# Attention and experts on one core: where the chosen experts' rows are loaded, which bank the gelu writes, and the order of the first loads and copies

## The chip, the cores and the metric

One core of one Trainium2 chip. The metric is device microseconds (us) of one execution. Engines are named PE (TensorE), ACT (ScalarE), DVE (VectorE), POOL (GpSimd) and SP (SyncE, which here only issues DMAs).

## The reference

For x of shape 4 x 512 x 128 (2048 tokens of 128 numbers), all in float32:

```python
xn = layernorm(x)
kv = (xn @ w_kv_down) @ w_kv_up          # k and v: 16 heads of 64
q  = xn @ w_q
att = softmax(causal(q k^T / 8))         # per batch and head, 512 x 512
attn_out = (att @ v) @ w_out
top1 = argmax(xn @ Wg.T)                 # one of 8 experts a token
xhat = layernorm(xn)
expert_out = sum_e (top1 == e) * (gelu((xhat*s_e + b_e) @ W1_e + b1_e) @ W2_e + b2_e)   # 32 hidden units an expert
result = x + attn_out + expert_out
```

## The kernel before

**Units.** The 16 heads are taken as 8 pairs, so there are 32 units of one pair and one batch (`UNITS`), in rounds of 8. Loop variable `u` counts units. Each engine has its own program, written out in order by hand, and the engines meet only at semaphores; nothing reorders the work. In `step(u)` PE computes the scores of unit u in three sets (`scores_of`), the products of unit u-2 with the values (`pv`), the next unit's queries, values and keys (`project_q`, `project_v`, `project_k`), and turns the probabilities of unit u-1 (`turn`, line 886, five parts `m` = 0 to 4). DVE takes the row minima (line 644), ACT the exponentials (line 431), POOL multiplies the probabilities by the reciprocals of their sums (`normalise`, line 339), which `turn` waits for by `g_n`. A float32 matrix product is made of three products of rounded parts: a high part is written by ACT (QH, KH, xh, lines 412, 416, 403) and the low part, the rest, by DVE (QL, KL, xl, lines 630, 634, 598).

**Start.** SP issues the four loads of x (line 241), four small row loads, w1 and the rest of the weights; ACT issues w_kv_down, the first columns of w_kv_up and w_q (lines 373 to 377). DVE takes batch 0's statistics, then batch 1's, the inverse root (`newton`), normalises batch 0 (line 578), takes batch 2's statistics, makes the low parts, batch 3's statistics, QL of unit 0, then aggregates batches 1 to 3 (line 560), `newton(1)`, raises `v_rn`, makes KL of unit 0, copies `cols8` and starts unit 0's minima. POOL waits for `v_rn`, normalises the 12 tiles of batches 1 to 3 (line 328) and only then begins `normalise`. PE folds the first key and value weights (`fold(0)`, line 800), turns batch 0 (`turn_inputs`, line 805), projects, and then `columns()` (line 811) turns the small rows, which needs all five loads of `d_small`, w1 among them. Between scores set 1 and set 2 of unit 0, PE turns batch 1, for which it needs `g_xn` from POOL.

**End.** The output is 40 blocks (`output_block`, lines 1039, 1040, 1045; 3 products each): for each of 4 batches, 8 of attention pairs and 2 of experts. Each block needs a high part by ACT (`split_high`, line 459) and a low part by DVE (`split_low`, line 753) or, for every fourth, POOL (line 368), in a ring of 6 buffers. The experts' hidden values are 8 products (`hidden`, line 1004, float32, n = 0 to 7 in the order batch 0 group 0, batch 0 group 1, batch 1 group 0, ...); ACT takes gelu into `gT` in SBUF (line 529), and DVE multiplies by `chosen` (line 771), which holds 1 where the token chose the expert. `chosen` is loaded by 32 broadcasting DMAs from `picks_dram` (line 290): batch 0's eight into PR, the other 24 into PT, after `s_y` says that the last `pv` (line 895) has read PT. `hidden` uses three PSUM banks, so n=3 to n=7 stand inside the output loop; a block's expert part waits for its product. DVE's order there is `keep` of the last unit (line 668, after the last `pv`), then for n = 0 to 7: product n, low part of block n+4. SP last issued a DMA for w_out at unit 24 or 25 (line 277) and is then idle until `s_t` of the last units.

The functions that the change and the prediction touch:

Of the kernel before, what the change touches and what calls it, by code (L numbers as in the profile page):

```python
# [22 lines left out]
P = 128  # L23
# [4 lines left out]
def attention_and_experts(nc, x, w_kv_down, w_kv_up, w_q, w_out, wg, ln_scale, ln_bias, w1, b1, w2, b2, out):  # L28
# [16 lines left out]
    with ExitStack() as ctx:  # L45
# [6 lines left out]
        def sem(name):  # L52
# [59 lines left out]
        chosen = [PR[1][1][:, 0:G * T].rearrange("p (g t) -> p g t", g=G), PT[0][:, 0:G, :], PT[0][:, G:2 * G, :],  # L112
                  PT[1][:, 0:G, :]]
# [11 lines left out]
        gT = w_free[:, 0:G * TOK].rearrange("p (g t) -> p g t", g=G)  # L125
# [103 lines left out]
        def source(n):  # L229
            b, r = n // BLOCKS, n % BLOCKS  # L230
            c = slice(b * T, (b + 1) * T)
            return yT[:, r, c] if r < PAIRS else gT[:, r - PAIRS, c]
# [6 lines left out]
        def _(sp):  # L239
            for b in range(B):  # L240
                sp.dma_start(x_sb[:, b * TT:(b + 1) * TT, :], x_v[:, b * TT:(b + 1) * TT, :]).then_inc(d_x[b], 16)
# [3 lines left out]
            sp.dma_start(b1_rows[:], b1.rearrange("(g e) h -> g (e h)", g=G)).then_inc(d_small, 16)  # L245
            sp.dma_start(w1_sb, w1.rearrange("e d h -> d e h")).then_inc(d_small, 16)
# [32 lines left out]

            sp.wait_ge(s_t, 5 * (UNITS - 1))  # L280
            for b in range(B):
                sp.dma_start(x_again[b].rearrange("p (t c) -> p t c", c=C), x_v[:, b * TT:(b + 1) * TT, :]).then_inc(d_xa[b], 16)
            for b in range(B):
                if b == 0:
                    sp.wait_ge(s_t, 5 * UNITS)
                if b == 1:
                    sp.wait_ge(s_y, UNITS)
                for e in range(E):
                    g, p = e // (E // G), e % (E // G) * HID
                    sp.dma_start(chosen[b][p:p + HID, g, :],  # L290
                                 picks_dram[e:e + 1, b * T:(b + 1) * T].to_broadcast([HID, T])).then_inc(d_chosen[b], 16)
# [79 lines left out]
        def _(act):  # L371
# [5 lines left out]
            act.dma_start(wq_raw[:, 0:2 * P], w_q[:, 0:2 * P]).then_inc(d_wq[0], 16)  # L377
            act.wait_ge(p_wdT, 1)
# [107 lines left out]
            def step(u, k, scores=True, turns=True, more=True):  # L486
                kp = (k - 1) % ROUND
                if scores:
                    for h in range(2):
                        exps(u, k, 0, h)  # L490
                    between(u)
                    if u < 2:
                        high_queries_of(u + 1, 1 - k % 2)
                    for h in range(2):
                        exps(u, k, 1, h)
                if more and u >= 2:
                    high_queries_of(u + 1, 1 - k % 2)
# [7 lines left out]
                if more:  # L505
                    values(u + 1, (k + 1) % ROUND)
                    high_keys(u + 1, 1 - k % 2)
# [5 lines left out]
            high_queries_of(0, 0)  # L513
            rsqrt(1)
            high_keys(0, 0)
# [10 lines left out]
            for n in range(G * B):  # L526
                b, g = n // G, n % G
                act.wait_ge(p_hid, n + 1)
                nc.scalar.activation(gT[:, g, b * T:(b + 1) * T], hbank[n % 3][:], ACT.Gelu,
# [14 lines left out]
        def _(dve):  # L544
# [54 lines left out]

            dve.wait_ge(d_x[0], 16)  # L600
# [3 lines left out]
            dve.wait_ge(d_x[1], 16)  # L604
            statistics(0, x_sb, range(TT, 2 * TT))
            newton(0)
            normal(0, xn, x_sb, range(TT)).then_inc(v_xn, 1)
            dve.wait_ge(d_x[2], 16)
            statistics(0, x_sb, range(2 * TT, 3 * TT))
            low_queries(0)  # L610
            low_inputs(0)
            low_folded(0)
            dve.wait_ge(d_x[3], 16)
# [13 lines left out]

            def low_queries_of(u, i):
                dve.wait_ge(a_q, u + 1)
                nc.vector.tensor_tensor(QL[i][:], bx[:], QH[i][:].bitcast(F32), ALU.subtract).then_inc(v_q, 1)  # L630

            def low_keys(u, i):
                dve.wait_ge(a_k, u + 1)
                nc.vector.tensor_tensor(KL[i][:], bx[:], KH[i][:].bitcast(F32), ALU.subtract).then_inc(v_k, 1)  # L634
# [100 lines left out]
            low_queries_of(0, 0)  # L735
# [5 lines left out]
            low_keys(0, 0)  # L741
# [24 lines left out]
            for n in range(G * B):  # L766
# [3 lines left out]
                c = gT[:, g, b * T:(b + 1) * T]  # L770
# [331 lines left out]
```

## Time and profile before

| | us |
|---|---|
| median of 3 runs | 377.11 (376.52 to 377.49) |
| the profiled execution | 377.1 |
| its span in the trace | 375.4 |
| PE busy | 356.0 (95%) |
| DVE busy | 311.8 (83%) |
| POOL busy | 300.0 (80%) |
| ACT busy | 266.0 (71%) |

The span is that of the instructions; 1.7 us of the execution lie around it. Busy shares are averages over the start, the 32 units and the output, which have different limits. The chain of work that ended last is followed back from the last instruction to whatever released each step.

### The profile page before, as it was taken

The numbers are of one execution on the slowest core, as the hardware profiler recorded it, in microseconds if no ns is written. First come the engines' busy times: TensorE is split into PE (matmuls) and PEld (weight loads), VectorE is DVE, ScalarE is ACT, GpSimd is POOL, SyncE is SP. The second block draws the span as 40 slices with busy tenths as digits, with TensorE's granted clock in tenths as the row PEclk, the third lists the DMA queues.
The fourth block names the chain that finished last, engine by engine and source line by source line (L and its number), as shares of the span: only waits on it lengthen the run. The fifth ranks groups of instructions, "written<-read, shape, count | busy, mean of one in ns | idle before, by whom it ended". The sixth has DMA issues, their size and how long they took to land.

```text
span 375.4 us, 7503 instructions
## 1 busy us (share of the span) xinstructions
PE 356.0 (95%) x2532; PEld 264.3 (70%) x2532; DVE 311.8 (83%) x1038; ACT 266.0 (71%) x790; POOL 300.0 (80%) x299
## 2 busy tenths in 40 slices
PE   3878999999999999999999999999999999988995
PEld 2657777777777777777777777777777777644673
DVE  4766888988887888999999999999998889557983
ACT  2367777766677677777777777777777888656780
POOL 2299999888888899899999999999999999612441
PEclk9999999999999999999999999999999999999999
DMA  8200000001000000210000000300000000442001
GB/s 232 85 0 3 0 2 1 2 31 56 2 10 7 2 0 3 43 64 2 1 3 0 2 3 28 114 1 3 0 2 2 0 3 0 144 117 76 30 29 56
DMA packets 15177, 10.85 MB, mean 29 GB/s; under 512 B 4194, under 2 KB 12940, under 8 KB 15116
## 3 DMA queue, kind: packets, MB, share of 16 engines
q1 hardware_dynamic: 14564, 9.92, 9.2%
q10 hardware_dynamic: 576, 0.46, 0.4%
q8 instruction: 20, 0.33, 0.3%
q14 instruction: 17, 0.14, 0.1%
HBM read 6.84 MB, written 1.18 MB: 21 GB/s over the span
## 4 chain that ended last, share of the span: by engine, by line
PE 86%; DVE 4%; ACT 3%; SPq 3%; DMA 2%; issue 1%; ACTq 0%; DVEq 0%
PE s L878 19%; PE by L895 19%; PE pt L886 14%; PE bx L849 8%; PE bx L855 7%; PE by L864 6%; PE by L886 4%; SPq L290 3%; PE pt L1039 2%; PE pt L1045 2%; PE pt L1040 2%; DMA yT<-in_L_attn_w_kv_up_dram 1%; ACT PR L431 1%; PE bx L800 1%; PE bx L817 1%; DVE s L644 1%
## 5 line engine op out<-in xcount | busy, mean ns | idle before, releaser
L339 POOL TENSOR_SCALAR PR<-PR,rden 128x512 f32<-128x512 f32 (+3 forms) x256 | 273.6, 1090 | 24.1 <-DVE rden L656 24.1
L431 ACT ACTIVATE PR<-s,mn 128x512 f32<-128x512 f32 (+3 forms) x256 | 131.9, 527 | 57.9 <-DVE mn L644 57.9
L644 DVE CUSTOM_DVE_ANT_0 s<-s,pos_qk 128x512 f32<-128x512 f32 (+3 forms) x256 | 117.6, 522 | 1.2 <-PE s L878 1.0
L895 PE MATMUL by<-PT,VS 128*64 128x256 f32 (+3 forms) x512 | 76.0, 439 | 0.3 <-issue 0.3
L886 PE MATMUL pt<-ident,PR 128*128 128x128 f32 x512 | 66.5, 273 | 0.3 <-DVE PT L662 0.3
L886 PEld LDWEIGHTS pt<-ident,PR 128*128 128x128 f32 x512 | 59.5, 140 | 9.7 <-issue 1.1
L895 PEld LDWEIGHTS by<-PT,VS 128*64 128x64 f32 x512 | 34.3, 136 | 39.4 <-issue 33.2
L431 ACT ACTIVATION_READ_ACCUMULATOR PR<-s,mn 128x1 f32 x256 | 52.3, 204 | 0.0
L878 PE MATMUL s<-KH,QH 64*128 64x512 f32 (+3 forms) x256 | 47.0, 364 | 2.3 <-ACT KH L416 2.3
L440 ACT ACTIVATE PT<-pt 128x512 f32<-128x512 f32 (+2 forms) x96 | 40.5, 457 | 9.7 <-PE pt L886 9.7
L662 DVE COPY PT<-pt 128x512 f32<-128x512 f32 (+2 forms) x96 | 45.6, 503 | 1.2 <-PE pt L886 1.2
L878 PE MATMUL s<-KL,QH 64*128 64x512 f32 (+3 forms) x256 | 42.6, 329 | 0.0
L878 PE MATMUL s<-KH,QL 64*128 64x512 f32 (+3 forms) x256 | 42.1, 326 | 0.0
L634 DVE TENSOR_TENSOR KL<-bx,KH 128x512 fp32r<-128x512 f32 x32 | 22.1, 691 | 19.3 <-ACT KH L416 19.1
L644 DVE DVE_READ_ACCUMULATOR2_ANT mn<- 128x1 f32 x256 | 36.6, 143 | 0.0
L630 DVE TENSOR_TENSOR QL<-bx,QH 128x512 fp32r<-128x512 f32 x32 | 22.1, 692 | 16.9 <-ACT QH L412 16.9
L878 PEld LDWEIGHTS s<-KH,QH 64*128 64x128 f32 x256 | 24.5, 188 | 14.6 <-issue 9.8
L864 PE MATMUL by<-w_v,xh 128*128 128x256 f32 x128 | 27.5, 307 | 1.0 <-DVE xl L598 1.0
L878 PEld LDWEIGHTS s<-KL,QH 64*128 64x128 f32 x256 | 24.8, 191 | 2.7 <-DVE KL L634 1.5
L878 PEld LDWEIGHTS s<-KH,QL 64*128 64x128 f32 x256 | 24.9, 191 | 1.6
L668 DVE COPY yT<-by 128x512 f32<-128x512 f32 x32 | 21.7, 677 | 5.2 <-PE by L895 5.0
L849 PE MATMUL bx<-xh,w_qk 128*128 128x512 f32 x64 | 24.8, 471 | 0.8 <-ACT xh L403 0.8
(176 smaller groups left out, 528.7 us busy)
## 6 DMA issues: line engine op xcount, KB each, us to landing
w_qk<-w_later SPq DMA_DIRECT2D x6, 256.0 KB, 2.3
PT<-picks_dram SPq DMA_DIRECT2D x24, 64.0 KB, 2.1
yT<-in_L_attn_x_dram SPq DMA_DIRECT2D x4, 256.0 KB, 4.7
PR<-in_L_attn_x_dram SPq DMA_DIRECT2D x4, 256.0 KB, 4.2
yT<-in_L_attn_w_kv_up_dram SPq DMA_DIRECT2D x2, 384.0 KB, 5.3
w_v<-w_later SPq DMA_DIRECT2D x3, 256.0 KB, 2.5
out_dram<-VS SPq DMA_DIRECT2D x3, 256.0 KB, 2.3
w_later<-in_L_attn_w_out_dram SPq DMA_DIRECT2D x1, 512.0 KB
```

The lines of the kernel that those rows point to most:

```text
L339: last = nc.gpsimd.tensor_scalar(rows, rows, rden[i][:, col:col + 1], None, ALU.mult)
L431: last = nc.scalar.activation(PR[i][h][:, ROWS[j]:ROWS[j] + w], src[:, c0:c0 + w], ACT.Exp, scale=-1.0, bias=mn[i][:, col:col + 1], accum_ ...
L440: last = nc.scalar.activation(PT[h][:, 0:j + 1, j * P:(j + 1) * P], src[:, c0:c0 + (j + 1) * P].rearrange("p (t c) -> p t c", c=P), ACT.Copy)
L630: nc.vector.tensor_tensor(QL[i][:], bx[:], QH[i][:].bitcast(F32), ALU.subtract).then_inc(v_q, 1)
L644: last = nc.vector.tensor_tensor_reduce(out=src[:, c0:c0 + w], in0=src[:, c0:c0 + w], in1=pos_qk[:, 512 - w:512], scale=1.0, scalar=3.0e38 ...
L662: last = nc.vector.tensor_copy(PT[h][:, 0:j + 1, j * P:(j + 1) * P], src[:, c0:c0 + (j + 1) * P].rearrange("p (t c) -> p t c", c=P))
L849: last = mm(bx[:], w_qk[:, k % 2, w, :], xx[:, c], start=n == 0, stop=n == 2)
L855: last = mm(bx[:], w_qk[:, k % 2, w, :], xx[:, c], start=n == 0, stop=n == 2)
L864: last = mm(by[:, 2 * P * t:2 * P * (t + 1)].rearrange("p (q c) -> p q c", q=2), xx[:, c], w_v[:, :, w, :], start=n == 0, stop=n == 2)
L878: last = mm(pair[h][:, c0:c0 + w], q[i][own, j * P:(j + 1) * P], kk[i][own, 0:w], start=t == 0, stop=t == 2)
L886: last = nc.tensor.transpose(dst[:, c0 + t * P:c0 + (t + 1) * P], PR[i][h][:, ROWS[j] + t * P:ROWS[j] + (t + 1) * P], ident[:])
L895: last = mm(by[h * DH:(h + 1) * DH, j * P:T], VS[s][:, j, i * P + h * DH:i * P + (h + 1) * DH], PT[h][:, j, j * P:T], start=j == 0, stop=j ...
```

## The change

- The load of `chosen` goes into the buffer that the product is written to (`gated`, columns 512 to 4607 of the `w_later` area, in place of `gT`). All but batch 3's first group are issued right behind w_out's load (28 DMAs); the last 4, whose place is under w_out, wait for `v_w`.
- Gelu is written back to its PSUM bank, and DVE reads it there. `hidden` has five banks: n=0 to 4 stand ahead of the last `pv`, n=5 to 7 in the output loop.
- At the start, x of batches 1 to 3 is loaded from ACT's queue behind its other loads; SP holds w1 and all behind it until batch 3's x is there. PE makes 10 identity transposes, the turn of w_kv_down, 10 more, later 5 and 4 (`spin`), into an unused bank. DVE takes the statistics of batches 1 to 3 later, and makes QL and KL of unit 0 ahead of the aggregates. Each tile of batch 0 is signalled by itself. ACT makes the high keys and queries of units 0 and 1 earlier.

```diff
@@ -109,8 +109,6 @@
         by_expert = xhat[0:E, :, :].rearrange("e t c -> e (t c)")
-        chosen = [PR[1][1][:, 0:G * T].rearrange("p (g t) -> p g t", g=G), PT[0][:, 0:G, :], PT[0][:, G:2 * G, :],
-                  PT[1][:, 0:G, :]]
         logits_dram = nc.dram_tensor("logits_dram", [E, TOK], F32).ap()
@@ -122,7 +120,10 @@
-        gT = w_free[:, 0:G * TOK].rearrange("p (g t) -> p g t", g=G)
+        def gated(g, b):
+            c = T + (g * B + B - 1 - b) * T
+            return w_free[:, c:c + T]
@@ -229,7 +230,7 @@
             c = slice(b * T, (b + 1) * T)
-            return yT[:, r, c] if r < PAIRS else gT[:, r - PAIRS, c]
+            return yT[:, r, c] if r < PAIRS else gated(r - PAIRS, b)
@@ -237,12 +238,12 @@
         def _(sp):
-            for b in range(B):
-                sp.dma_start(x_sb[:, b * TT:(b + 1) * TT, :], x_v[:, b * TT:(b + 1) * TT, :]).then_inc(d_x[b], 16)
+            sp.dma_start(x_sb[:, 0:TT, :], x_v[:, 0:TT, :]).then_inc(d_x[0], 16)
             sp.dma_start(rows8[:, 0, :], wg).then_inc(d_small, 16)
...
             sp.dma_start(b1_rows[:], b1.rearrange("(g e) h -> g (e h)", g=G)).then_inc(d_small, 16)
+            sp.wait_ge(d_x[B - 1], 16)
             sp.dma_start(w1_sb, w1.rearrange("e d h -> d e h")).then_inc(d_small, 16)
@@ -277,18 +278,23 @@
+            def choices(b, g):
+                for p in range(E // G):
+                    e = g * (E // G) + p
+                    sp.dma_start(gated(g, b)[p * HID:(p + 1) * HID, :],
+                                 picks_dram[e:e + 1, b * T:(b + 1) * T].to_broadcast([HID, T])).then_inc(d_chosen[b], 16)
+            for b in range(B):
+                for g in range(G):
+                    if (b, g) != (B - 1, 0):
+                        choices(b, g)
             sp.wait_ge(s_t, 5 * (UNITS - 1))
...
                 sp.dma_start(x_again[b].rearrange("p (t c) -> p t c", c=C), x_v[:, b * TT:(b + 1) * TT, :]).then_inc(d_xa[b], 16)
-            for b in range(B):
-                if b == 0:
-                    sp.wait_ge(s_t, 5 * UNITS)
-                if b == 1:
-                    sp.wait_ge(s_y, UNITS)
-                for e in range(E):
-                    g, p = e // (E // G), e % (E // G) * HID
-                    sp.dma_start(chosen[b][p:p + HID, g, :],
-                                 picks_dram[e:e + 1, b * T:(b + 1) * T].to_broadcast([HID, T])).then_inc(d_chosen[b], 16)
+            sp.wait_ge(v_w, 1)
+            choices(B - 1, 0)
             for n, (b, t0, t1, _) in enumerate(PARTS):
@@ -375,6 +381,8 @@
             act.dma_start(wq_raw[:, 0:2 * P], w_q[:, 0:2 * P]).then_inc(d_wq[0], 16)
+            for b in range(1, B):
+                act.dma_start(x_sb[:, b * TT:(b + 1) * TT, :], x_v[:, b * TT:(b + 1) * TT, :]).then_inc(d_x[b], 16)
             act.wait_ge(p_wdT, 1)
@@ -488,11 +496,13 @@
                         exps(u, k, 0, h)
-                    between(u)
                     if u < 2:
                         high_queries_of(u + 1, 1 - k % 2)
+                    between(u)
                     for h in range(2):
                         exps(u, k, 1, h)
+                    if u == 0:
+                        high_keys(u + 1, 1 - k % 2)
                 if more and u >= 2:
@@ -504,15 +514,16 @@
                     values(u + 1, (k + 1) % ROUND)
-                    high_keys(u + 1, 1 - k % 2)
+                    if u > 0:
+                        high_keys(u + 1, 1 - k % 2)
                 if turns:
...
             high_queries_of(0, 0)
+            high_keys(0, 0)
             rsqrt(1)
-            high_keys(0, 0)
             values(0, 0)
@@ -526,7 +537,7 @@
                 act.wait_ge(p_hid, n + 1)
-                nc.scalar.activation(gT[:, g, b * T:(b + 1) * T], hbank[n % 3][:], ACT.Gelu,
+                nc.scalar.activation(tb[n % 5][:], tb[n % 5][:], ACT.Gelu,
                                      bias=bias_h[:, g:g + 1]).then_inc(a_hid, 1)
@@ -597,19 +608,29 @@
+            def low_queries_of(u, i):
+                dve.wait_ge(a_q, u + 1)
+                nc.vector.tensor_tensor(QL[i][:], bx[:], QH[i][:].bitcast(F32), ALU.subtract).then_inc(v_q, 1)
+            def low_keys(u, i):
+                dve.wait_ge(a_k, u + 1)
+                nc.vector.tensor_tensor(KL[i][:], bx[:], KH[i][:].bitcast(F32), ALU.subtract).then_inc(v_k, 1)
             dve.wait_ge(d_x[0], 16)
...
             variance(0)
-            dve.wait_ge(d_x[1], 16)
-            statistics(0, x_sb, range(TT, 2 * TT))
             newton(0)
-            normal(0, xn, x_sb, range(TT)).then_inc(v_xn, 1)
-            dve.wait_ge(d_x[2], 16)
-            statistics(0, x_sb, range(2 * TT, 3 * TT))
+            for t in range(TT):
+                normal(0, xn, x_sb, (t,)).then_inc(v_xn, 1)
             low_queries(0)
...
             low_folded(0)
+            dve.wait_ge(d_x[1], 16)
+            statistics(0, x_sb, range(TT, 2 * TT))
+            low_queries_of(0, 0)
+            dve.wait_ge(d_x[2], 16)
+            statistics(0, x_sb, range(2 * TT, 3 * TT))
             dve.wait_ge(d_x[3], 16)
@@ -624,14 +645,6 @@
                 nc.vector.tensor_tensor(pick[:], pick[:], tops[1], ALU.is_ge).then_inc(v_pick, 1)
-            def low_queries_of(u, i):
-                dve.wait_ge(a_q, u + 1)
-                nc.vector.tensor_tensor(QL[i][:], bx[:], QH[i][:].bitcast(F32), ALU.subtract).then_inc(v_q, 1)
-            def low_keys(u, i):
-                dve.wait_ge(a_k, u + 1)
-                nc.vector.tensor_tensor(KL[i][:], bx[:], KH[i][:].bitcast(F32), ALU.subtract).then_inc(v_k, 1)
@@ -732,13 +745,12 @@
-            low_queries_of(0, 0)
+            low_keys(0, 0)
             ordered(last)
...
             dve.sem_inc(v_rn, 1)
-            low_keys(0, 0)
             dve.wait_ge(p_rows, 1)
@@ -767,8 +779,7 @@
                 dve.wait_ge(a_hid, n + 1)
-                c = gT[:, g, b * T:(b + 1) * T]
-                nc.vector.tensor_tensor(c, chosen[b][:, g, :], c, ALU.mult).then_inc(v_gm, 1)
+                nc.vector.tensor_tensor(gated(g, b), tb[n % 5][:], gated(g, b), ALU.mult).then_inc(v_gm, 1)
                 split_low(n + 4)
@@ -788,9 +799,16 @@
             mm = nc.tensor.matmul
+            def spin(n):
+                for m in range(n):
+                    nc.tensor.transpose(sbank[1][1][:, m % TT * P:(m % TT + 1) * P], ident[:], ident[:])
             pe.wait_ge(g_const, 1)
+            spin(10)
             pe.wait_ge(d_wd, 16)
             nc.tensor.transpose(by[:, 0:P], wd, ident[:]).then_inc(p_wdT, 1)
+            spin(10)
             pe.wait_ge(a_wdT, 1)
@@ -802,6 +820,8 @@
                 for j in range(TT):
+                    if b == 0:
+                        pe.wait_ge(v_xn, j + 1)
                     last = nc.tensor.transpose(tbank[b][:, j * P:(j + 1) * P], xn[:, b * TT + j, :], ident[:])
@@ -980,8 +1000,8 @@
             fold(0)
-            pe.wait_ge(v_xn, 1)
             turn_inputs(0)
+            spin(5)
             pe.wait_ge(v_fold, 1)
@@ -990,6 +1010,7 @@
             columns()
+            spin(4)
             for u in range(UNITS):
@@ -999,9 +1020,9 @@
                 b, g = n // G, n % G
-                if n >= 3:
-                    pe.wait_ge(a_hid, n - 2)
-                mm(hbank[n % 3][:], w1s[:].rearrange("p e h -> p (e h)")[:, g * P:(g + 1) * P],
+                if n >= 5:
+                    pe.wait_ge(v_gm, n - 4)
+                mm(tb[n % 5][:], w1s[:].rearrange("p e h -> p (e h)")[:, g * P:(g + 1) * P],
                    xhatT[:, b * T:(b + 1) * T], start=True, stop=True).then_inc(p_hid, 1)
@@ -1019,8 +1040,10 @@
             hidden(1)
+            hidden(2)
             pe.wait_ge(a_xhatT, 4)
-            hidden(2)
+            hidden(3)
+            hidden(4)
@@ -1047,6 +1070,8 @@
                     pe.wait_ge(v_n, UNITS)
+                if b == 1:
+                    pe.wait_ge(v_gm, G * B)
                 if b >= 2:
@@ -1066,8 +1091,8 @@
             for n in range(G * B):
-                if n >= 3:
-                    hidden(n)
+                if 5 <= n + 3 < G * B:
+                    hidden(n + 3)
                 output_block(n + EARLY)
```

## Rows read from the trace of the kernel before

**Rows 1.** The chain of waits of the whole span, share by engine.

```profile
PE 86%; DVE 4%; ACT 3%; SPq 3%; DMA 2%; issue 1%; ACTq 0%; DVEq 0%
```

**Rows 2.** Busy by engine from 328.5 to 349.1 us: PE, PEld, DVE, ACT, POOL, clock, DMA.

```profile
328.50:349.10 20.60, 17.02 (x63) 9.28 (x64) 13.50 (x18) 13.03 (x23) 4.31 (x3) 1.00 0.33 88
```

**Rows 3.** The chain in order of time at the end: start, us, what.

```profile
325.38 0.86 PE s L1004 x2
...
328.50 2.33 PE by L895 x16
...
341.41 2.14 DMA PT<-picks_dram
...
348.90 0.50 PE pt L1045
...
350.11 0.23 PE pt L1039
...
351.51 0.44 PE by L1056 x4
...
352.64 0.43 PE pt L1032
```

**Rows 4.** The timeline at the end: start, duration, engine, line, operation, count, idle before.

```profile
327.74 1.28 ACT L529 ACT_TABLE_LOAD   x1
...
330.84 10.99 SPq L290 DMA_DIRECT2D PT<-picks_dram  x24
330.85 0.69 DVE L668 COPY yT<-by 128x512 f32<-128x512 f32 x1 [3.96 <-PE by L895]
...
334.19 0.69 ACT L529 ACTIVATE w_later<-s,bias_h 128x512 f32<-128x512 f32 x1 [2.80 <-PE s L1004]
...
344.36 1.65 POOL L368 TENSOR_TENSOR KL<-yT,KH 128x512 fp32r<-128x512 f32 x1 [7.61 <-ACT KH L459]
344.70 0.62 ACT L459 ACTIVATE xl<-yT 128x512 fp32r<-128x512 f32 x1
344.78 1.77 DVE L771 TENSOR_TENSOR w_later<-PT,w_later 128x512 f32<-128x512 f32 x1
```

**Rows 5.** The timeline at the start, in the same columns.

```profile
1.22 0.30 POOL L311 TENSOR_SCALAR_AFFINE_SELECT ident<-ident 128x128 f32<-128x128 f32 x1 [0.23 <-POOL ident L310]
...
2.37 0.52 ACTq L377 DMA_DIRECT2D yT<-in_L_attn_w_q_dram  x1
...
4.38 0.87 DVE L555 BATCH_NORM_STATS2 stats<-yT 128x6 f32<-128x128 f32 x4 [4.38 <-DMA yT<-in_L_attn_x_dram]
...
6.87 2.04 PE L800 MATMUL pt<-yT 128*128 128x256 f32 x4 [2.30 <-DMA yT<-in_L_attn_w_kv_up_dram]
...
8.71 1.06 PE L805 MATMUL pt<-ident,yT 128*128 128x128 f32 x4
...
9.81 0.60 ACT L403 ACTIVATE xh<-pt 128x512 fp32r<-128x512 f32 x1
...
12.83 0.69 DVE L630 TENSOR_TENSOR QL<-bx,QH 128x512 fp32r<-128x512 f32 x1 [0.26 <-ACT QH L412]
...
15.16 0.48 PE L811 MATMUL pt<-ident,rows 8*128 8x8 f32 x3
...
16.00 0.69 DVE L634 TENSOR_TENSOR KL<-bx,KH 128x512 fp32r<-128x512 f32 x1
```

**Rows 6.** The times from issue to landing of the four loads of x.

```profile
DMA to landing us min/median/max: 3.6/4.7/5.9
```

**Rows 7.** The timeline of POOL from 16.1 us, and its first operation of unit 1.

```profile
16.11 4.67 POOL L328 TENSOR_SCALAR yT<-yT,mv,nrm 128x128 f32<-128x128 f32 x6 [13.12 <-DVEq L740]
...
33.90 1.57 POOL L339 TENSOR_SCALAR PR<-PR,rden 128x512 f32<-128x512 f32 x1
```

**Rows 8.** PE's last turn of unit 0, in the timeline.

```profile
35.56 0.63 PE L886 MATMUL by<-ident,PR 128*128 128x128 f32 x4
```

**Rows 9.** PE busy, granted clock, DMA share, GB/s from 26.8 to 30.0 us.

```profile
26.80:30.00 3.20, 3.20 (x18) 0.50 0.00 0
```

## The prediction

> **What bounds the kernel now.** I read the chain of waits first: 86% of the span is PE's own work one behind the other, so what can be won lies where PE waits, at the two ends [rows 1]. The view by stretches shows the end: from 328.5 to 349.1 us PE is busy 17.0 of 20.6 us by modelled ends, while DMAs are busy a third of the time [rows 2]. The chain in order of time says why: the last product with the values is over at 330.83, and then the chain leaves PE for 24 issues on SP, which take 10.99 us, a landing of 2.14 us, and DVE's catching up, until PE resumes at 348.90 [rows 3, 4]. At the start I read the timeline: PE has nothing until 6.87, when w_kv_up has landed [rows 5]. From 16.11 POOL has no idle time: 12 tiles of normalising, then unit 0's probabilities, whose last are over at 33.90, when unit 1's first begins [rows 7]. PE turns unit 0's last part at 35.56, so it can come at most 1.66 us earlier before it meets POOL [rows 7, 8].
>
> **The end.** PE's work from 328.50 to the end of the first block after 348.90 (block 13, 349.13) is by rows: the last product with the values 2.33; twelve blocks (2 to 13) of three products at 0.23, so 0.70 a block, 8.40; five hidden products, two instructions and 0.86 each, 4.30; one mask product 0.43 [rows 3]. Sum 15.46. The stretch took 20.63, so 5.2 us are waiting; that is the most this part can give back. Behind it the chain is PE's products and rows (0.44 a batch) to the end [rows 3], and there I change nothing.
>
> What replaces the wait. The 28 loads that can go early start behind w_out's, whose queue position is at the 25th unit; at the spacing of the 24 (10.99 / 24 = 0.46) they hold SP for 12.8 us, with nothing behind them until the last units, 50 us or more later, so I cost them at zero; if a compute engine slowed under them, the price would be some part of these 12.8 us. The last 4 take 1.8 us and the landing 2.1, behind `v_w` and the four loads of x; they are wanted last of all. So `d_chosen` has no part in the chain any more.
>
> What is late next. Two more hidden products (3 and 4) stand ahead of the last product with the values: 1.72 us of PE, so that one ends at 332.55 and DVE's copy of it (0.69) at 333.25 [rows 4]. Behind this copy stand, in DVE's order, all 8 products with the choice and the low parts. I take 0.69 for a product from PSUM, by the copy from PSUM, and the same for a low part. For n = 0 to 7 DVE then has two operations a turn, 1.35 us, less where POOL takes the low part (blocks 7 and 11): low part of block 4 at 334.6, of 5 at 335.9, of 6 at 337.3, of 8 at 339.3, of 9 at 340.7, of 10 at 342.0, of 12 at 343.4. PE by its own sum: block 2 and 3 to 333.95, hidden 5 and block 4 to 335.5, hidden 6 and block 5 to 337.1, hidden 7 and block 6 to 338.65, block 7 339.35, mask and block 8 340.5, block 9 341.2, block 10 at 342.2, block 12 at 343.6. So DVE and PE run side by side and waits of 0.1 to 0.3 us are left. ACT has gelu 0.69 and a high part 0.62 a turn, 1.31, and starts at 329.0 behind its table load, so it is ahead [rows 4]. Gelu into PSUM is not in the trace; by the nearest rows it is between 0.62 and 0.69, and hidden either way.
>
> A risk is visible: a product with two operands in SBUF that met POOL's subtraction took 1.77 in place of 0.69, 1.08 more [rows 4]. The new product has one operand in PSUM, but two low parts will still fall under POOL's two operations. I take half a price, 0.5 us. The end is then worth 5.2 - 0.5 = 4.7 us; bounds 2.5 (every POOL operation stalls DVE in full, twice 1.08, and 0.5 of waits) and 5.2.
>
> The Trainium skill (SBUF — State Buffer, section Who interferes with whom) says that a VectorE instruction with two SBUF inputs contends with a GpSimd instruction that reads SBUF and one with at most one SBUF input does not. The 1.77 agrees with its first half; by its second half the eight new products never pay, and the sum would stay at 4.7, with the low parts alone exposed.
>
> **The start.** Loads: ACT's three further issues at 0.52 end at 2.89 + 1.56 = 4.45; ACT's next work is the copy of w_kv_down's turn, for the fold, and the fold stands behind the spins (below) anyway, so nothing is lost there [rows 5]. If it came late, the price would be these 1.56 at most. x of batch 0 took 3.6 us to land [rows 6]; alone on its queue, but still beside ACT's queue, I take 4.2 for 4.38, bounds 3.6 and 4.4. w_kv_up's first columns no longer share with three more loads of x and land before the spins end.
>
> Spins: a turn of four took 1.06 us at the start, 0.265 each, 0.22 in a row when loads overlap; 20 of them are 4.4 us from 1.52, when the identity is written [rows 5]. With w_kv_down's turn between, `fold(0)` starts at 6.1 to 6.4, not at 6.87. If PE's clock is up by then, its 2.04 become about 1.0. That the durations at the start are those of the low level shows by comparison: the records say a granted clock of 0.5, 1.2 GHz, only from 26.8 to 30.0, after a time in which PE had little to do, and PE's 3.2 us there would have been 1.6 at 2.4 GHz [rows 9]. I take a fold that ends at 7.3 (bounds 7.2 and 8.4; 8.91 before).
>
> Then DVE is the limit. Its normalised tiles are ready at 8.1 (the statistics of batch 1 no longer stand ahead of `newton`), and each is turned at once. xh is copied 8.35 to 8.95 (9.81 before). Behind it DVE has xl 0.69, two folded low parts 0.8, the statistics of batch 1 0.87, and QL starts at 11.3, not 12.83: 1.5 us gained [rows 5]. But now the statistics of batches 2 and 3 (1.74) and KL (0.69) stand between QL and the aggregates, where before the aggregate followed at once. So `v_rn` comes 1.74 + 0.69 - 1.5 = 0.9 us later, and POOL starts at 17.0. PE turns batch 1 behind POOL's fourth tile, at 17.0 + 3.1 = 20.1, so PE stands idle for some 4 us after unit 0's second set, and its clock may be low again behind that. Unit 0's first minimum no longer has KL between `v_rn` and itself: 0.9 - 0.7, within 0.3 us of before.
>
> What the start gives is then set by POOL: its last operation of unit 0 ends at 34.8, so PE's turn comes from 35.56 to 34.8, 0.8 us earlier [rows 7, 8]. The earlier keys and queries on ACT, the per-tile signals and QL ahead are what lets PE arrive there in time: the low stretch of 26.8 to 30.0 costs 1.6 now, and in the new order falls earlier, where PE waits anyway. I cost them at nothing beyond the 0.8. The 5 and 4 spins stand in PE's waits for xh (0.6) and for KH (0.6); without this cover they would cost 0.5 to 1.1 and 0.4 to 1.0. From unit 2 on PE is the chain and POOL has room again. Bounds of the start: a gain of 1.9 (x of batch 0 at 3.6, POOL at 16.0) and a loss of 0.5 (fold at 8.4, everything in DVE 1 us later than I took).
>
> **Sum.** The profiled execution took 377.1, as the median (377.11), its span 375.4 with 1.7 around it. 377.1 - 4.7 - 0.8 = 371.6.
>
> **Rivals.**
> 1. DVE binds in the output loop: behind the later copy at 333.25 its 14 operations at 0.69 take 9.7 us; if three or four of them pay 1.08, block 13 comes at 346 to 347, and the end gives 2.3 to 3. For it: DVE was busy 13.5 of the 20.6 us [rows 2] and idle just where it is idle again, before the copy. Against it: the new product has one SBUF operand. 373.6.
> 2. The start gives more: POOL isn't met because x lands at 3.6 and DVE has less idle time than I took; 2 us in place of 0.8. 370.3. Against it: DVE has one operation more before `v_rn` than it had.
> 3. The start gives nothing or loses 0.5: the clock rises only behind the fold, DVE is 1 us later, POOL begins at 18. 372.6. The Trainium skill (TensorE: Matmul & The Clock Gate, section What's actually happening) has the clock rise behind sustained work at a point that varies from run to run; the same four turns at 1.06 us at 8.71 and 0.63 at 35.56 agree with two levels [rows 5, 8]. By it this rival and the forecast would differ from run to run of one kernel.
> 4. Slower than before: SP now holds w1 until the last x is there. The four loads took 3.6 to 5.9 us [rows 6]; batch 3's, issued near 4, may be there at 10, and w1, as slow, at 16, while `columns()` (at 15.16 before) is wanted at 13 and unit 0's scores stand behind it. Each us beyond POOL's start (17) is a us of the whole; slower than before decides beyond 17 + 5.5 = 22.5, where w1 at 24 would give 378.6. Against it: nothing else is loading then.
> 5. That the change doesn't do what it says: the early loads would wait for something late. SP's queue has nothing between w_out and the end, so the chance is nil.
>
> **How the numbers follow.** Forecast 0.55 (its own range 370.6 to 372.6), rival 1 0.17, rival 2 0.13, rival 3 0.11, rival 4 0.04. 371.6 is the likeliest's. The range takes in rivals 1 to 3 and the bounds near them: 369.6 to 374.0. A measurement tells about 0.3%, 1.1 us, from no change: faster 0.94, within 0.02, slower 0.04.
>
> **What would show it.** In the changed profile: SP's 28 issues near 240 to 252 us and no wait of DVE for a DMA at the end (end right); the last product with the values ending some 1.7 us later against the last turns, and block 13 near 344 less the start's gain; if DVE shows operations over 1 us there, rival 1. POOL's first tile near 17, its first operation of unit 1 near 34.8, and PE's turn of unit 0 directly behind it (start right); POOL at 16 or below, rival 2. Wrong altogether if PE's chain in the units differs from before by more than the start gives.

## The result

The changed kernel took 372.15 us (median of 4 runs, 372.08 to 373.05), the kernel before 376.81 (376.32 to 377.49): ratio 0.9882, 95% interval 0.9867 to 0.9898, so 4.4 us faster by the ratio (the medians lie 4.7 apart). I had forecast 371.6 from 377.1, 5.5 us. The profiled execution of the changed kernel took 373.05 with a span of 371.3; its other three took 372.1 to 372.2. It is the one with the longest stretch of low clock, which matters below.

First the end, in the chain of waits of the changed kernel in order of time (start, us, what), against [rows 3]:

```profile
331.02 2.33 PE by L915 x16
...
333.98 0.68 DVE w_later L782
...
341.26 1.10 DVE KL L765
...
344.16 1.73 DVE QL L765
345.89 0.04 issue
345.93 0.51 PE pt L1068
...
347.84 0.44 PE by L1081 x4
```

SP has left the chain. Batch 0's output rows begin at 347.84, not at 351.51, though the last product with the values began 2.5 us later, at 331.02 against 328.50: two hidden products (1.72) stand ahead of it and the start is 0.8 late. Between the two DVE leads. The timeline (start, duration, engine, line) says why it is so close:

```profile
241.79 13.10 SPq L285 DMA_DIRECT2D w_later<-picks_dram  x28
...
321.66 1.78 SPq L285 DMA_DIRECT2D w_later<-picks_dram  x4
...
330.99 0.66 ACT L540 ACTIVATE bx<-bx,bias_h 128x512 f32<-128x512 f32 x1
...
333.38 0.69 DVE L681 COPY yT<-by 128x512 f32<-128x512 f32 x1 [5.68 <-PE by L915]
...
333.98 0.68 DVE L782 TENSOR_TENSOR w_later<-s,w_later 128x512 f32<-128x512 f32 x1
...
340.29 1.52 POOL L374 TENSOR_TENSOR KL<-yT,KH 128x512 fp32r<-128x512 f32 x1 [5.62 <-ACT KH L467]
340.58 0.68 DVE L782 TENSOR_TENSOR w_later<-s,w_later 128x512 f32<-128x512 f32 x1
...
341.18 1.18 DVE L765 TENSOR_TENSOR KL<-yT,KH 128x512 fp32r<-128x512 f32 x1
...
343.60 1.73 POOL L374 TENSOR_TENSOR QL<-yT,QH 128x512 fp32r<-128x512 f32 x1 [1.79 <-ACT QH L467]
344.08 1.79 DVE L765 TENSOR_TENSOR QL<-yT,QH 128x512 fp32r<-128x512 f32 x1
```

The early loads hold SP for 13.10 us from 241.79, and DVE waits for no DMA any more. It is idle for 5.68 us ahead of the copy and then works without a pause. The eight products with the choice (line 782) all took the same, from the view of that line (duration in ns: least, median, most):

```profile
L782 DVE TENSOR_TENSOR w_later<-s,w_later x6: 677/680/682, 334.0 to 340.6; 128x512 f32<-128x512 f32 x6
L782 DVE TENSOR_TENSOR w_later<-bx,w_later x2: 677/678/680, 336.4 to 342.3; 128x512 f32<-128x512 f32 x2
```

Two of the eight ran while POOL did: the one at 333.98 beside a low part of POOL from 333.37 to 334.66, and the one at 340.58 beside POOL's of 340.29. The low part of DVE at 341.18, with both operands in SBUF, met the same POOL operation and took 1.18.

Then the start, the timeline against [rows 5, 7, 8]:

```profile
4.06 0.87 DVE L566 BATCH_NORM_STATS2 stats<-yT 128x6 f32<-128x128 f32 x4 [4.06 <-DMA yT<-in_L_attn_x_dram]
...
5.84 1.03 PE L818 MATMUL pt<-yT 128*128 128x256 f32 x4
...
11.07 0.67 DVE L613 TENSOR_TENSOR QL<-bx,QH 128x512 fp32r<-128x512 f32 x1
...
13.43 0.69 DVE L617 TENSOR_TENSOR KL<-bx,KH 128x512 fp32r<-128x512 f32 x1
...
16.71 3.90 POOL L334 TENSOR_SCALAR yT<-yT,mv,nrm 128x128 f32<-128x128 f32 x5 [13.72 <-DVEq L753]
...
19.89 0.48 PE L825 MATMUL pt<-ident,yT 128*128 128x128 f32 x1 [3.50 <-POOL yT L334]
```

x is there 0.3 us earlier, QL begins 1.8 and KL 2.6 us earlier, and POOL, which all of batches 1 to 3 wait for, is 0.6 us later. PE stands idle for 3.50 us ahead of batch 1's turn. From 16 to 36 us (PE busy, granted clock, DMA share, GB/s), first the changed kernel, then the kernel before:

```profile
16.00:36.00 20.00, 15.32 (x75) 0.66 0.01 2
```

```profile
16.00:36.00 20.00, 16.48 (x100) 0.91 0.01 2
```

A mean of 0.66 between the two levels means 13.6 of the 20 us at 0.5. By the same sum the 0.91 of before is 3.6 us at 0.5, the stretch of [rows 9]. But this column misses a part: ahead of the first fall that it records it reads 1.00, whatever the operations take. In the kernel before it reads 1.00 from 16 to 20 us, and yet the same pair of products takes 0.63 us there and 0.40 at 25.99:

```profile
16.00:20.00 4.00, 4.00 (x21) 1.00 0.01 2
```

```profile
16.50 0.63 PE L878 MATMUL s<-KH,QL 64*128 64x512 f32 x2
...
20.13 0.60 PE L805 MATMUL pt<-ident,yT 128*128 128x128 f32 x4
...
25.99 0.40 PE L878 MATMUL s<-KH,QL 64*128 64x512 f32 x2
```

The long durations end at 19.90, so by my estimate that execution ran at the low level for 3.9 + 3.6 = 7.5 of the 20 us. In the changed kernel the pair takes 0.39 already at 13.90, so there the column hides nothing behind 16 us.

One table carries the rest. The landmarks are: the start of unit 2's scores; SP's issue of the second loads of x, which the last turn of unit 30 releases; the first output rows; the start of the last step that the chain names, at DVE's last sums; the span.

| profiled execution | unit 2 | loads of x | output rows | last step | span |
|---|---|---|---|---|---|
| before | 36.19 | 318.27 | 351.51 | 371.98 | 375.4 |
| changed | 37.01 | 319.09 | 347.84 | 368.31 | 371.3 |

Before unit 2 the changed kernel lost 0.8 us; from unit 2 to the loads both took 282.08, so the 28 early loads cost nothing that shows; the next stretch went from 33.24 to 28.75, 4.49 us less; 20.47 in both; and from there to the end of the span 3.42 and 2.99, 0.43 less, which nothing in the forecast had.

### The profile page after: what moved, and what is told of

Read it like the earlier page. It is cut to its first block, busy times and chain, and to the rows that moved or that the text cites. A ratio compares the mean times of both kernels' runs of the same rounds, so it can differ in the third digit from the quotient of the medians.

```text
span 371.3 us, 7561 instructions
## 1 busy us (share of the span) xinstructions
PE 359.3 (97%) x2561; PEld 267.8 (72%) x2561; DVE 310.2 (84%) x1038; ACT 266.4 (72%) x790; POOL 300.8 (81%) x299
## 3 DMA queue, kind: packets, MB, share of 16 engines
q10 hardware_dynamic: 2160, 1.25, 1.1%
HBM read 6.84 MB, written 1.18 MB: 22 GB/s over the span
## 4 chain that ended last, share of the span: by engine, by line
PE 87%; DVE 7%; ACT 2%; DMA 1%; POOL 1%; issue 1%; DVEq 0%; POOLq 0%
PE by L915 19%; PE s L898 19%; PE pt L906 15%; PE bx L869 7%; PE bx L875 7%; PE by L884 6%; PE by L906 4%; PE pt L1062 2%; PE pt L1068 2%; PE pt L1063 2%; DVE w_later L782 1%; PE s L1025 1%; DMA yT<-in_L_attn_x_dram 1%; PE bx L818 1%; PE bx L837 1%; DVE s L657 1%
## 5 line engine op out<-in xcount | busy, mean ns | idle before, releaser
L657 DVE DVE_READ_ACCUMULATOR2_ANT mn<- 128x1 f32 x256 | 35.2, 138 | 0.0
L420 ACT ACTIVATE QH<-bx 128x512 fp32r<-128x512 f32 x32 | 19.1, 597 | 9.5 <-PE bx L869 8.1
```

Of the source, the lines that this page charges most:

```text
L657: last = nc.vector.tensor_tensor_reduce(out=src[:, c0:c0 + w], in0=src[:, c0:c0 + w], in1=pos_qk[:, 512 - w:512], scale=1.0, scalar=3.0e38 ...
```

## The experiments

All ratios are against the kernel before in the same session, whose median was 376.31 for e1 to e4, 376.87 for e5 to e8 and 376.56 for e9 to e12.

**The two ends apart.** Each has one part of the change's diff alone:

- e1, only the end: `gated`, `choices` behind w_out, gelu in `tb[n % 5]`, `hidden` with five banks.
- e2, only the start: the loads of x, `spin`, the order on ACT and DVE up to unit 1.

> The kernel before with the end of the change alone: early loads of the choice, gelu in its bank, five banks; the start is that of before. The changed trace shows the end giving 4.5 us (last turns to first output rows) and the start losing 0.8 us in the profiled execution. If the end alone makes the gain: 376.8 - 4.5 = 372.3, and the changed kernel at 372.15 got nothing from its start. If the start gives the 0.8 us that I forecast: 373.0.

Measured: 372.31 (371.66 to 372.67), ratio 0.9886 (0.9869 to 0.9903).

> The kernel before with the start of the change alone: loads, spins, order on DVE and ACT; the end is that of before. Theory 1 (what the start wins up to unit 0 is lost again by a low clock between 20 and 33 us): 376.6 to 377.6, with a granted clock of 0.5 for 8 to 14 us of the trace. Rival (the forecast's start term holds): 376.0. Unit 2's scores begin at 36.1 in the trace of before; theory 1 expects 36 to 37, the rival 35.3.

Measured: 377.49 (377.24 to 378.94), ratio 1.0032 (1.0020 to 1.0044).

As far as these runs can tell, the end alone is the whole gain: 0.9886 and the 0.9882 of the changed kernel can't be told apart. Both intervals are 0.6 us wide to either side, so a start worth 0.8 us isn't excluded by these two ratios alone; what speaks against it is the traces below. The stretch of e1 is 28.75 us again (317.26 to 346.01). Alone, the start makes the kernel slower by 1.2 us. Two rows of e2, one of its chain (unit 2's scores) and one of its timeline near the end, and then that row in the kernel before:

```profile
36.03 1.80 PE s L893 x18
...
344.95 1.11 DVE L777 TENSOR_TENSOR w_later<-PT,w_later 128x512 f32<-128x512 f32 x1 [2.75 <-DMA PT<-picks_dram]
```

```profile
343.57 0.69 DVE L771 TENSOR_TENSOR w_later<-PT,w_later 128x512 f32<-128x512 f32 x1 [1.25 <-DMA PT<-picks_dram]
```

Against the trace of before, this execution loses nothing up to unit 2 (36.03 for 36.19) and 0.93 us at the old end: the last wait of DVE for the choice is 2.75 us where it was 1.25, and the stretch is 34.17 us, not 33.24. Why that load landed later I did not settle; with the new end no DVE operation waits for it, so the changed kernel doesn't pay. How the 1.2 us divide between the two ends isn't shown, because the landmark of before is itself not a fixed one.

e1 has the very start of before, yet it reached unit 2 a microsecond earlier.

```profile
35.15 1.81 PE s L883 x18
```

Its timeline shows where it gained that microsecond:

```profile
16.14 0.40 PE L883 MATMUL s<-KH,QL 64*128 64x512 f32 x2
...
19.23 0.66 PE L810 MATMUL pt<-ident,yT 128*128 128x128 f32 x4 [0.34 <-POOL yT L334]
```

Here PE's operations are short from 16.14 at the latest, in the trace of before only from 19.90; so the turn of batch 1 begins at 19.23 and not at 20.13. The column of the clock says 0.91 from 16 to 36 us in both. So the start of one kernel differs by 1 us from execution to execution, and my row of before (36.19) was a late one: of 35 further executions of that kernel 18 had a span under 375.0 us and 17 one over it, and the profiled one had 375.4.

The start of the change moves as much. Three profiled executions hold the same start up to unit 2: the changed kernel, e2, and e7 (below), whose edit is at the end. PE waited 3.49 to 3.50 us ahead of batch 1's turn in each, and the clock's mean from 16 to 36 us was 0.66, 0.74 and 0.83; unit 2 came at 37.01, 36.03 and 35.37. The window and the landmark of e7:

```profile
16.00:36.00 20.00, 14.27 (x87) 0.83 0.01 2
```

```profile
35.37 1.79 PE s L905 x18
```

None of the three is ahead of e1's 35.15, and the best is 0.2 us behind it.

**What the transposes are worth.** e3 takes all four groups of them out:

```diff
-            spin(10)
...
-            spin(10)
...
-            spin(5)
...
-            spin(4)
```

> The changed kernel without its 29 identity transposes, all else as changed. If the transposes are worth something, it is by the higher clock for fold, projections and first scores: PE's work before 15.4 us would take some 2 us more and DVE's v_rn would come up to 1 us later: 372.6 to 373.2. If DVE's order and POOL set the start (rival), they are worth nothing and the low stretch may even end sooner, as PE is busy nearer to it: 371.8 to 372.3.

Measured: 373.77 (373.6 to 373.96), ratio 0.9927 (0.9913 to 0.9941), 1.7 us slower than the changed kernel. The rival (worth nothing) is out. The timeline shows the fold at its long duration (1.03 in the changed kernel), though it starts 0.7 us earlier, and POOL starts at 17.39, not 16.71:

```profile
5.14 2.04 PE L816 MATMUL pt<-yT 128*128 128x256 f32 x4 [0.87 <-DMA yT<-in_L_attn_w_kv_up_dram]
```

**What the first loads are worth.** e9 loads x as the kernel before did:

```diff
-            sp.dma_start(x_sb[:, 0:TT, :], x_v[:, 0:TT, :]).then_inc(d_x[0], 16)
+            for b in range(B):
+                sp.dma_start(x_sb[:, b * TT:(b + 1) * TT, :], x_v[:, b * TT:(b + 1) * TT, :]).then_inc(d_x[b], 16)
...
-            sp.wait_ge(d_x[B - 1], 16)
...
-            for b in range(1, B):
-                act.dma_start(x_sb[:, b * TT:(b + 1) * TT, :], x_v[:, b * TT:(b + 1) * TT, :]).then_inc(d_x[b], 16)
```

> The changed kernel with its first loads as before: all four of x from SP, nothing held back. Theory (x of batch 0 and the fold's weights land sooner when alone, and DVE's chain from x is what leads to POOL's start): x lands at 4.4 for 4.06, the fold starts at 6.9 for 5.84, POOL at 17.3 for 16.7; 372.6 to 373.2. Rival (the loads are covered by the transposes and DVE's order): 372.1.

Measured: 373.98 (372.64 to 375.3), ratio 0.9928 (0.9902 to 0.9954), 1.7 us slower by the ratios. Its six runs fall into two groups, three at 372.6 to 373.2 and three at 374.8 to 375.3; the traced one, at 375.04, is of the upper, so its rows show more than the median loss. In its timeline x lands at 4.44 and the fold waits for its weights:

```profile
7.08 2.05 PE L816 MATMUL pt<-yT 128*128 128x256 f32 x4 [0.30 <-DMA yT<-in_L_attn_w_kv_up_dram]
...
18.31 9.32 POOL L334 TENSOR_SCALAR yT<-yT,mv,nrm 128x128 f32<-128x128 f32 x12 [15.31 <-DVEq L751]
```

POOL starts 1.6 us later than in the changed kernel. The first 20 transposes had ended at 6.8 and the fold began at 7.08, again at the low level. So taking out the loads or the transposes costs some 1.7 us each, and yet the start as a whole gives nothing that can be told: something in it gives that back.

**Where it is given back.** First the clock. e4 fills PE's idle time ahead of batch 1's turn:

```diff
+                if u == 0:
+                    for m in range(30):
+                        nc.tensor.transpose(pt[0][:, m % TT * P:(m % TT + 1) * P], ident[:], ident[:])
                 if u + 1 < B:
                     pe.wait_ge(g_xn, u + 1)
```

> The changed kernel with 30 more identity transposes (3.3 us at the high clock) in PE's idle time ahead of the turn of batch 1, into the bank that the turn overwrites; nothing else is changed. Theory 1 (the clock falls because PE stands idle from 16.3 to 19.9 and costs the start its gain): no stretch at 0.5 from 20 to 33 us, unit 2's scores at 35.5 or earlier in place of 36.94, and 370.6 to 371.3. Rival (POOL's later start, 16.7 for 16.1, sets the start and the clock is incidental): 372.1, or 372.4 if the transposes reach past POOL's fourth tile.

Measured: 371.99 (371.3 to 372.04), ratio 0.9876 (0.9859 to 0.9892): no gain that can be told. But its profiled execution shows the bound of the prediction. Timeline, then PE's clock from 16 to 36 us:

```profile
34.60 0.66 PE L909 MATMUL by<-ident,PR 128*128 128x128 f32 x4 [0.56 <-POOL PR L345]
```

```profile
16.00:36.00 20.00, 17.18 (x119) 0.91 0.01 2
```

PE's last turn of unit 0 waits for POOL, at 34.60; I had 34.8. Unit 2's scores begin at 35.25, 1.8 us earlier than in the profiled execution of the changed kernel. Against the old start of e1 (35.15) that is nothing: when the old start's clock rises early, it gets there too, since its POOL began at 16.05. So the clock explains the late profiled execution, and POOL explains why a good one (e7's 35.37) gains nothing. One thing blurs the time of e4: from the chain's last step to the end of the span it took 3.95 us, the changed kernel 2.99, so of the 1.96 us that it was ahead at the loads of x (317.13) 0.96 were lost in the last piece. Then DVE's order, e5:

```diff
-            low_keys(0, 0)
             ordered(last)
...
             dve.sem_inc(v_rn, 1)
+            low_keys(0, 0)
```

> The changed kernel with one edit: DVE makes KL of unit 0 behind v_rn again, as before the change. It takes 0.69 us out of the way to POOL's start: POOL at 16.0 in place of 16.7, PE's turn of batch 1 at 19.2 in place of 19.9. If that term is what the start lost (theory 1), everything behind comes 0.6 us earlier, 371.5 to 371.7. Rival (PE's low clock hides it): 372.1, with a low stretch as long as in the changed kernel.

Measured: 370.52 (370.38 to 370.81), ratio 0.9836 (0.9817 to 0.9854): 1.7 us faster than the changed kernel, over twice what the 0.69 us of KL would give. Three rows of its timeline and its clock:

```profile
15.98 9.32 POOL L334 TENSOR_SCALAR yT<-yT,mv,nrm 128x128 f32<-128x128 f32 x12 [12.98 <-DVEq L752]
16.62 0.80 PE L898 MATMUL s<-KL,QH 64*128 64x512 f32 x2 [2.36 <-DVE KL L617]
20.29 1.05 PE L825 MATMUL pt<-ident,yT 128*128 128x128 f32 x4
```

```profile
16.00:36.00 20.00, 17.17 (x108) 0.83 0.01 2
```

POOL starts 0.73 us earlier, and PE's 3.5 us of idle time ahead of the turn have become 2.36 ahead of KL's scores, with work behind them; the mean clock is 0.83 for 0.66. It reached unit 2 at 34.75. That is 2.26 us ahead of the changed kernel's trace, but only 0.62 ahead of e7's, which has the changed kernel's order of KL and the same mean clock; e10 (below), a second execution of e5's start, came to 34.89, also at 0.83. So 0.5 to 0.7 us are POOL's earlier start; the rest of the 1.7 may be clock, whose mean over the whole span was 0.989 to 0.995 in e5's four executions and 0.981 to 0.989 in the changed kernel's. Why it should be better there is not shown. e11 fills the wait:

```diff
+                        if u == 0 and n == 0 and t == 2:
+                            for m in range(20):
+                                nc.tensor.transpose(pt[0][:, m % TT * P:(m % TT + 1) * P], ident[:], ident[:])
                         if n == 0 and t == 2:
                             pe.wait_ge(v_k, u + 1)
```

> The changed kernel with KL behind v_rn (e5), and 20 transposes in PE's wait for KL inside unit 0's first set of scores (2.36 us in e5). If part of e5's 1.6 us came from the clock, which in e5 was low from about 18 to 21 us, the filled wait keeps it up and PE's last turn of unit 0 meets POOL at 33.8: 370.0 to 370.3, clock 0.995 or more. If POOL's earlier start alone made e5's gain: 370.5.

Measured: 370.46 (370.38 to 371.38), ratio 0.9843 (0.9824 to 0.9861), the same as e5. In its trace PE waits for POOL again, earlier than in e4:

```profile
33.88 0.66 PE L909 MATMUL by<-ident,PR 128*128 128x128 f32 x4 [0.71 <-POOL PR L345]
```

So once POOL starts at 16.0, more clock brings nothing that can be told; POOL is the bound at 33.8. e6 (on e4) takes four tiles out of POOL's way (`normal_inputs(b)` is the body of the loop over a batch's tiles):

```diff
-            for b in range(1, B):
+            for b in range(1, B - 1):
                 normal_inputs(b)
...
                     normalise(u, k % 2, n)
+                if u == 0:
+                    normal_inputs(B - 1)
```

> The kernel of e4 (30 transposes in PE's idle time), and POOL normalises batch 3's four tiles behind unit 0's probabilities instead of ahead of them. In e4 PE's last turn of unit 0 waited 0.56 us for POOL, whose last operation for it ended at 34.55. Theory 1 (POOL's run of 12 tiles bounds the start once the clock is up): POOL's part of unit 0 ends at 31.5, the turn no longer waits, unit 2's scores begin at 34.6 or earlier for 35.18, 371.0 to 371.5. Rival (the units behind take the gain back, ACT and DVE being as late): 372.0.

Measured: 370.39 (369.98 to 370.67), ratio 0.9831 (0.9812 to 0.9850), 1.7 us faster than e4. In the traces the loads of x come at 316.05 for 317.13, 1.08 us earlier; the last piece, 3.04 us for 3.95, makes up the rest of what they differ by. The wait of unit 0's last turn on POOL is gone, and the chain shows it one unit on:

```profile
34.66 8.52 POOL PR L348 x8
43.18 0.04 issue
43.22 0.66 PE by L914 x4
43.88 1.72 PE s L906 x18
```

Unit 1's last turn is at 43.22; in the changed kernel it was at 46.48. POOL has no idle time up to there, so this is the next bound.

**The rest of the end.** DVE's idle 5.68 us are used. `product(n)` is the product with the choice and its two waits, as in the loop. The loop now makes products only from n = 3 and low parts only from n = 2:

```diff
-            for n in range(2, 4):
+            for n in range(2, 6):
                 split_low(n)
+            for n in range(3):
+                product(n)
             keep(UNITS - 1, PAIRS - 1, B - 1)
```

> The changed kernel; at the end DVE makes the low parts of blocks 4 and 5 and the first three products with the choice ahead of its copy of the last unit, where it is idle for 5.7 us, instead of behind it. From the last turns to batch 0's output rows the changed kernel took 28.75 us (33.24 before), of which by the sum of PE's rows 1.0 us are waits. Theory (DVE's chain behind the copy is what is left of the wait): 27.7 to 27.9, whole 371.1 to 371.3. Rival (POOL's two low parts that met DVE's, or ACT's order, set it): 28.5 to 28.75, whole 371.9 to 372.2.

Measured: 371.3 (370.76 to 371.38), ratio 0.9852 (0.9833 to 0.9871). From the loads of x (317.47) to the output rows (345.55) it took 28.08 us, 0.67 less than 28.75. By the sum of PE's rows (1.0 us of waits, worked out in the next section) DVE's order was two thirds of what was left; about 0.3 us remain.

**Together.** e8 is e6 with e7, e10 is e5 with e7, and e12 has the edits of e11, e6 and e7.

> The edits of e6 and e7 together. If both ends are independent, the gains add: 1.0 from the end and 0.7 from the start, 370.4. If the units between take the start's part back, 371.1.

Measured: 370.34 (369.35 to 370.98), ratio 0.9828 (0.9804 to 0.9851).

> The edits of e5 (KL behind v_rn) and e7 (DVE's products ahead of its last copy) together. They lie at the two ends; e5 gave 1.6 and e7 0.85 us against the changed kernel. If they add: 369.7. If the last output load's landing, which took from 3.0 to 4.6 us behind the last sum in the traces so far, takes one of them: 370.3, as with e8.

Measured: 370.18 (370.1 to 370.33), ratio 0.9829 (0.9813 to 0.9846).

> All together: KL behind v_rn with its wait filled (e11), batch 3's tiles on POOL behind unit 0's probabilities (e6), and DVE's products first at the end (e7). Unit 2's scores at 33.8 to 34.2, the stretch from the last turns to the first output rows 28.1: 369.0 to 369.6. If the units between give nothing on: 370.3, as e8.

Measured: 369.12 (368.64 to 369.48), ratio 0.9800 (0.9782 to 0.9817), the fastest: 7.5 us below the kernel before and 3 below the changed one. In its trace there is no low stretch behind 16 us (first row), and unit 3's scores (second row) begin 3.9 us ahead of the changed kernel's 46.92, whose trace is a late one:

```profile
16.00:36.00 20.00, 17.24 (x128) 1.00 0.01 2
```

```profile
43.05 1.71 PE s L913 x18
```

e8 adds nothing to e6 in the medians and e10 only 0.3 us to e5, though in both traces the stretch at the end is 28.09 us. In e8's profiled execution 4.6 us lie between the chain's last step (364.63) and the end of the span (369.2); it is 3.0 in e2, e3, e5 to e7 and e10 to e12, 3.4 in e1, e9 and before, 3.95 in e4. That last piece, in which the output lands, hides part of what such small edits give. What makes it long I leave open.

## Why the prediction was right, and where it was not

The end, forecast as 4.7 us, was 4.49, and by e1 it is the whole gain that can be told. Most of its steps hold: the early loads at no cost (282.08 us from unit 2 to the loads of x in both), 13.10 us of SP for 12.8, and DVE next in line behind the later copy (333.38 for my 332.55, of which 0.8 is the late start). The waits left were 1.0 us by the rows of PE (1.72 + 2.33 + fifteen blocks at 0.70 + three hidden products at 0.86 + 0.43 = 17.6 from 329.30, against 18.54), where I had 0.5 and a little. The contention step was right in kind and too small: two low parts with both operands in SBUF met POOL and took 1.18 and 1.79, together 1.6 us more than 0.68 each, where I had put 0.5. Most of it fell into slack: behind them PE waited for DVE once, 0.31 us ahead of 345.93 by the timeline. All eight products with the choice took 0.68, two of them beside POOL. The Trainium skill's page SBUF — State Buffer, section Who interferes with whom, has it so: outside the two-port modes a VectorE instruction with at most one SBUF input doesn't contend with GpSimd, and one with two contends with a GpSimd instruction that reads SBUF; this trace agrees, with 0.68 at 340.58 and 1.18 at 341.18 beside one POOL operation. Gelu into PSUM took 0.66, inside my two bounds. Rival 1 (DVE binds) came true in its mildest form: DVE's order held back 0.67 us, as e7 shows, and not the 2 us that the rival had.

The start, forecast as 0.8 us, gave nothing that can be told: 0.9882 for the change and 0.9886 for its end alone. The step that failed stands in "I cost them at nothing beyond the 0.8" and the sentence before it, that the low stretch "falls earlier, where PE waits anyway". POOL came at 16.71 (my 17.0), and the wait of PE and the low clock behind it came as written. But the low stretch did not fall into waits alone, and it was not the same from one execution to the next: in three executions of this start the clock's mean from 16 to 36 us was 0.66 to 0.83, unit 2 came between 37.01 and 35.37, and in the latest of them scores and projections of two units ran at the long durations. With the clock kept up (e4) PE met POOL at 34.55, near my 34.8. The second part of the miss is the number I measured it against: 36.19 of one execution of before, where the same start in e1 had 35.15. POOL's bound of 34.8 plus its turn is 35.2 to 35.3, which is a gain of 0.8 to 0.9 on the one and none on the other. I had taken one execution's start for the kernel's, and that one had run at the low level up to 19.90.

So the number was in part luck. 372.15 lies 0.55 us from my 371.6 and 0.45 from rival 3's 372.6, and it is rival 3's start with the forecast's end. The last piece of the span, 0.43 us shorter in the changed trace, helped and was in neither.

Rival 3 (the start gives nothing or loses 0.5) is thus what happened in the start, but not for the reason that it gave: the fold did run at the high level (5.84, 1.03 us; it ended at 6.87, ahead of my bounds of 7.2 and 8.4), and POOL began 0.3 us earlier than I took; the low stretch lay behind, in units 0 and 1. The Trainium skill (TensorE: Matmul & The Clock Gate, section What's actually happening) has the point at which the clock rises vary from run to run; the two traces of the old start agree, with a rise at 19.90 in the one and by 16.14 in the other. The four executions of the changed kernel, with a mean clock of 0.981, 0.988, 0.989 and 0.989, took 373.05 and 372.1 to 372.2. Rival 4 did not come: w1 was issued at 8.71 and `columns()` ran at 12.69 without a wait for it.

## What to carry to other kernels

Loads that stand behind the last reader of a buffer can often go into the buffer that their product is written to; look for the moment when its last user before is done, here some 85 us earlier. At a start with several engines, ask of each operation pulled forward what it now stands ahead of: KL (0.69 us) ahead of one flag cost 1.7 us, 0.5 to 0.7 of it because a third engine's uninterrupted run began with that flag. Before you price a gain of a microsecond against a profile, compare the landmark in more than one execution, and read the clock also from the durations of like operations: ahead of its first recorded fall the column may read 1.00 where they take half as long again (0.63 us for 0.40).

## What the runs showed of the hardware that I had not expected

The same start, with the same wait of PE of 3.5 us at the same place, was followed by 13.6 us at 0.5 in one execution (mean of the 20 us 0.66) and by means of 0.74 and 0.83 in two others. So a difference of the mean clock between two single traces, as between the changed kernel (0.66) and e5 (0.83), is not by itself an effect of the edit. With 30 transposes in that wait (e4) the clock's first recorded fall came between 25 and 26 us and the mean was 0.91.

And two executions of the old start, both with a recorded mean of 0.91, reached unit 2 1.04 us apart. The record reads 1.00 from 16 to 20 us in both, but the pair of products at 16.50 took 0.63 us in the one and that at 16.14 0.40 in the other: by the durations the clock rose at 19.90 in the one and by 16.14 at the latest in the other, and only the durations show it.
